# New slot tables for a fused embedding, attention and feed-forward kernel; a reordered prologue that puts one pair's queries into the output banks

## What was changed

FULL and FIRST get new slots for nearly all their items. In FULL the four xT items stand in slots 0 to 3 (3 to 6 before), and qa, q, ka and k of index 0 stand before the first proj. In FIRST the weight load stands in slot 20 (13 before) and its first reader, wabs, in slot 37 (22 before), and the late items (`c.`) and the LayerNorm of the next batch are mixed over slots 0 to 13. LAST stays. In PRE_ITEMS the row sums, the scale and the diagonals stand in front of the split and the placing of the keys. The queries of the second pair (p = 1) are placed in the two banks of `o_ps`, and those of the first pair in `m_ps`. `fold` reads them out (`placed`: VectorE the first pair, ScalarE the second) as soon as it has `q_col`, ahead of the rest of `fold`; the gather for batch 1 stands last. The engines that read the flag `wide` wait on a semaphore of their own, given in the middle of `fold`.

```diff
@@ FULL
-    3: [("xT", 0)], 4: [("xT", 1)], 5: [("xT", 2)], 6: [("xT", 3)], 7: [("proj", 0)], 8: [("proj", 1)],
-    9: [("proj", 2), ("proj", 3), ("store", 0)], 10: [("proj", 4), ("proj", 5), ("proj", 6)],
...
-    42: [("gelu", range(4, 8)), ("down", 2), ("v", 1), ("base", 0), ("stat", 1)],
...
-    59: [("gT", 7), ("split", ("q", 1))], 60: [("down", 7)], 61: [("stats", 1)], 63: [("norm", 1)],
+    0: [("xT", 0)], 1: [("xT", 1)], 2: [("xT", 2)], 3: [("xT", 3)], 4: [("qa", 0), ("q", 0)], 5: [("ka", 0)],
+    6: [("k", 0)], 7: [("proj", 0)], 8: [("proj", 1)], 9: [("proj", 2), ("proj", 3), ("store", 0)],
+    10: [("xsum", 0), ("proj", 4), ("proj", 5)], 11: [("proj", 6)], 12: [("proj", 7)],
+    13: [("rstd", 0), ("load", 0), ("qa", 1)], 14: [("xq", 0), ("q", 1), ("xq", 1)],
+    15: [("k", 1), ("absq", 0)], 16: [("xqT", 0), ("xq", 2), ("sq", 0), ("xqT", 1)], 17: [("qa", 2)],
+    18: [("q", 2)], 19: [("up", 0)], 20: [("up", 1), ("xq", 3)], 21: [("xqT", 2)], 22: [("xq", 4), ("xqT", 3)],
+    23: [("qrow", 0), ("up", 2), ("up", 3), ("gelu", range(0, 4)), ("gq", 0)],
+    24: [("k", 2), ("k", 3), ("xqT", 4)], 25: [("up", 4)], 26: [("gq", 1), ("gT", 0)], 27: [("qa", 3)],
+    28: [("xq", 5), ("sk", 0), ("q", 3), ("xq", 6)], 29: [("down", 0)], 30: [("xqT", 5), ("gq", 2)],
+    31: [("xqT", 6)], 32: [("gT", 1)], 33: [("up", 5), ("sq", 1)], 34: [("up", 6)], 35: [("gq", 3), ("fro", 0)],
+    36: [("xq", 7), ("gT", 2), ("diag", 0), ("base", 0)], 38: [("split", ("k", 0))],
+    39: [("scale", 0), ("stat", 0)], 40: [("fro", 1), ("sk", 1)], 42: [("xqT", 7), ("fold", 0)],
+    43: [("down", 1)], 44: [("up", 7), ("absq", 1)], 45: [("qrow", 1)],
+    46: [("diag", 1), ("split", ("q", 0)), ("v", 0), ("v", 1), ("v", 2), ("stat", 1), ("gelu", range(4, 8))],
+    47: [("gq", 4), ("down", 2)], 48: [("gT", 3), ("fold", 1)], 49: [("gT", 4)],
+    50: [("down", 3), ("stage", 0)], 52: [("gq", 5), ("split", ("k", 1))], 53: [("scale", 1)],
+    54: [("gq", 6), ("gather", 0), ("gT", 5)], 55: [("split", ("q", 1)), ("down", 4)], 56: [("gT", 6)],
@@ FIRST
-    0: [("c.qa", 2)], 1: [("c.q", 2)], 2: [("c.qa", 3)], 3: [("c.q", 3), ("c.sq", 1)],
-    4: [("c.absq", 1), ("c.ka", 2)], 5: [("c.k", 2), ("c.fro", 1), ("c.qrow", 1)],
-    6: [("stats", 0), ("c.ka", 3)], 7: [("c.k", 3), ("c.sk", 1)], 8: [("c.diag", 1)],
-    9: [("c.stat", 1), ("norm", 0), ("xT", 0), ("xT", 1)],
-    10: [("c.scale", 1), ("c.fold", 1), ("xT", 2), ("xT", 3)], 11: [("c.split", ("k", 1))],
-    12: [("c.split", ("q", 1))], 13: [("wload", 0), ("ka", 0)], 14: [("k", 0)], 16: [("qa", 0), ("q", 0)],
-    17: [("ka", 1)], 18: [("k", 1)], 19: [("qa", 1), ("sk", 0)], 20: [("q", 1)], 21: [("qa", 2), ("sq", 0)],
-    22: [("wabs", 0), ("q", 2)], 23: [("qa", 3), ("absq", 0)], 24: [("q", 3), ("wsum", 0)],
-    25: [("ka", 2), ("sq", 1)], 26: [("k", 2), ("wsum", 1)], 27: [("qrow", 0), ("ka", 3)],
-    28: [("k", 3), ("absq", 1)], 29: [("sk", 1)], 31: [("tern", 0), ("load", 0)], 32: [("xsum", 0)],
-    33: [("fro", 0)], 36: [("wT", 0), ("fro", 1)], 37: [("wT", 1), ("base", 0), ("diag", 0), ("qrow", 1)],
-    38: [("tern", 1), ("stat", 0)], 39: [("va", 0), ("scale", 0), ("fold", 0)], 40: [("v", 0)],
-    41: [("diag", 1)], 42: [("stat", 1), ("scale", 1)],
-    43: [("wT", 2), ("fold", 1), ("split", ("k", 0)), ("gather", 0)], 44: [("va", 1)], 45: [("v", 1)],
-    46: [("va", 2)], 47: [("v", 2)], 48: [("va", 3), ("split", ("q", 0))], 49: [("v", 3)],
-    50: [("wT", 3), ("stage", 0), ("stats", 1)], 52: [("norm", 1)],
-    58: [("split", ("k", 1)), ("split", ("q", 1))],
+    0: [("c.ka", 2), ("c.k", 2)], 1: [("c.qa", 2)], 2: [("c.q", 2), ("stats", 0)], 3: [("c.ka", 3)],
+    4: [("c.k", 3)], 5: [("c.qa", 3), ("norm", 0)], 6: [("c.q", 3)], 7: [("xT", 0), ("c.sq", 1)],
+    8: [("c.absq", 1), ("xT", 1)], 9: [("c.fro", 1), ("c.sk", 1), ("c.qrow", 1)],
+    10: [("c.diag", 1), ("xT", 2)], 11: [("c.scale", 1), ("xT", 3)], 12: [("c.stat", 1)],
+    13: [("c.fold", 1), ("c.split", ("k", 1)), ("qa", 0), ("c.split", ("q", 1))], 14: [("q", 0)],
+    16: [("qa", 1)], 17: [("q", 1), ("xsum", 0)], 18: [("qa", 2)], 19: [("q", 2)],
+    20: [("wload", 0), ("qa", 3)], 21: [("q", 3), ("absq", 0)], 22: [("qrow", 0)], 23: [("ka", 0)],
+    24: [("k", 0)], 25: [("ka", 1)], 26: [("load", 0), ("sq", 0), ("k", 1), ("sq", 1)], 27: [("ka", 2)],
+    28: [("k", 2)], 29: [("fro", 0)], 30: [("sk", 0), ("fro", 1), ("split", ("k", 0))], 31: [("base", 0)],
+    33: [("diag", 0)], 34: [("va", 0), ("absq", 1)], 35: [("v", 0)], 36: [("qrow", 1)],
+    37: [("wabs", 0), ("ka", 3)], 38: [("k", 3)], 39: [("stat", 0)], 40: [("va", 1), ("fold", 0)],
+    41: [("v", 1), ("sk", 1)], 42: [("wsum", 0)], 43: [("diag", 1), ("scale", 1), ("scale", 0)],
+    44: [("split", ("q", 0))], 45: [("split", ("k", 1))], 46: [("wsum", 1)], 47: [("stat", 1)],
+    48: [("tern", 0), ("va", 2)], 49: [("v", 2), ("stage", 0)], 50: [("gather", 0), ("va", 3), ("tern", 1)],
+    51: [("v", 3)], 52: [("wT", 0)], 53: [("fold", 1), ("wT", 1)], 54: [("wT", 2)],
+    55: [("split", ("q", 1)), ("wT", 3)], 58: [("stats", 1)], 59: [("norm", 1)],
@@ PRE_ITEMS
-                  ("split", ("k", 0), 1), *[("place", ("k", p, j), 1) for j in range(2) for p in range(2)],
-                  ("sk", 0, 1), ("v", 1, 1), ("qrow", 0, 1), ("v", 2, 1), ("scale", 0, 1), ("diag", 0, 1),
-                  ("v", 3, 1), ("stat", 0, 1), ("split", ("q", 0), 1), ("gather", 0, 1), ("fold", 0, 2),
-                  *[("place", ("q", p, j), 2) for j in range(2) for p in range(2)])
+                  ("sk", 0, 1), ("qrow", 0, 1), ("scale", 0, 1), ("diag", 0, 1), ("v", 1, 1),
+                  ("split", ("k", 0), 1), ("stat", 0, 1), *[("place", ("k", p, j), 1) for j in range(2) for p in range(2)],
+                  ("split", ("q", 0), 1), ("v", 2, 1), ("v", 3, 1),
+                  *[("place", ("q", 1, j), 2) for j in range(2)], *[("place", ("q", 0, j), 2) for j in range(2)],
+                  ("fold", 0, 2), ("placed", 0, 2), ("placed", 1, 2), ("gather", 0, 2))
@@ TensorE
+            def place_pair(arg, bank):
+
+                which, p, j = arg
+                w = 0 if which == "k" else 1
+                pe.wait_ge(setup_step, FILLS)
+                pe.wait_ge(part_ready, w + 1)
+                for c in range(2):
+                    last = nc.tensor.matmul(bank, place[:, w, c, p * P:(p + 1) * P].bitcast(F32R),
+                                            rings[w][c][:, j * HALF:(j + 1) * HALF].bitcast(F32R),
+                                            start=(c == 0), stop=(c == 1))
+                return last
+
...
-                u = base + first[it]
+                u = base + first.get(it, 0)
                 bank = m_ps[:, u % 2, :]
                 late = it[0].startswith(LATE)
                 name, arg, beta, key = named(it, b)
                 if name not in R_NAMES:
                     beta = b - 1
+                if arg == ("q", 1, 0) or arg == ("q", 1, 1):
+                    place_pair(arg, o_ps[:, arg[2], :]).then_inc(o_placed, 1)
+                    return
...
+                    else:
+                        pe.wait_ge(q_placed, og + 1)
...
-                pe.wait_ge(fold_ready, 2 * b + i + 1)
+                pe.wait_ge(wide_ready, 2 * b + i + 1)
...
-                    for p in range(PAIRS):
-                        freed(pe, ROUNDS[-1][1][("place", ("q", p, half))])
+                    freed(pe, ROUNDS[-1][1][("place", ("q", 0, half))])
+                    pe.wait_ge(q_placed, half + 1)
@@ ScalarE
-                elif name == "place" and arg[0:2] != ("q", 0):
+                elif name == "place" and arg[0] == "k":
                     which, p, j = arg
-                    dst = (kh if which == "k" else qh)[0]
-                    if which == "q":
-                        act.wait_ge(q_col_ready, 1)
                     act.wait_ge(setup_step, FILLS)
                     act.wait_ge(unit_full, u + 1)
-                    nc.scalar.activation(dst[:, p, j * HALF:(j + 1) * HALF], m_ps[:, u % 2, :], ACT.Identity,
-                                         bias=k_col[:] if which == "k" else q_col[:, p:p + 1])\
-                        .then_inc(free(u), 1)
+                    nc.scalar.activation(kh[0][:, p, j * HALF:(j + 1) * HALF], m_ps[:, u % 2, :], ACT.Identity,
+                                         bias=k_col[:]).then_inc(free(u), 1)
+                elif name == "placed":
+                    act.wait_ge(q_col_ready, 1)
+                    act.wait_ge(o_placed, arg + 1)
+                    nc.scalar.activation(qh[0][:, 1, arg * HALF:(arg + 1) * HALF], o_ps[:, arg, :], ACT.Identity,
+                                         bias=q_col[:, 1:2]).then_inc(q_placed, 1)
@@ SyncE, stage
+                    sp.wait_ge(q_placed, HALVES)
@@ VectorE
-                elif name == "place":
-                    which, p, j = arg
-                    V.tensor_scalar(qh[0][:, p, j * HALF:(j + 1) * HALF], bank, q_col[:, p:p + 1],
```

(32 more changed lines are left out.)

## The program it belongs to

```python
h = take(projection, x)                                  # [4, 1024, 256]
def attn(x):                                             # x = layernorm(h)
    q, k, v = split_heads(x @ W_qkv + b_qkv)
    q_row_2 = max_n(sum_d(abs(q))) ** 2                  # per head
    k_col_2 = max_d(sum_n(abs(k))) ** 2
    denom = sqrt(sum(q * q)) * max_d(sum_n(abs(x)))
    sim = -(q_row_2 - 2 * q @ k.T + k_col_2) / denom
    return merge_heads(softmax(sim) @ v) @ W_proj + b_proj
def bitlinear(x, W, b):                                  # ternary weights, 8-bit tokens
    w_scale = mean(abs(W)); x_scale = max(abs(x), -1)
    Wq = clip(round(W / w_scale), -1, 1) * w_scale
    xq = clip(round(x * 127 / x_scale), -128, 127) * x_scale / 127
    return xq @ Wq.T + b
h = h + attn(layernorm(h))
h = h + bitlinear(gelu(bitlinear(layernorm(h), W1, b1)), W2, b2)
```

## Where the time went without the edit

| | |
|---|---|
| median of 3 runs | 863.4 us (861.02 to 863.54) |
| profiled execution | 861.15 us, span 859.4 us |
| PE (TensorE matmul) busy | 736.0 us, 86% |
| ACT (ScalarE) busy | 563.3 us, 66% |
| DVE (VectorE) busy | 507.4 us, 59% |
| POOL (GpSimd) busy | 159.4 us, 19% |
| mean granted TensorE clock | 0.932 |

### One profiled run, no edit

One profiled execution on the slowest core, in us unless ns is written; L12 is line 12 of the kernel. 1 busy time (PEld: TensorE's weight loads), 2 busy tenths in 40 slices (PEclk: granted clock), 3 DMA queues, 4 the chain that ended last, 5 costly groups with the idle time before them and its releaser, 6 DMA issues.

```text
span 859.4 us, 12346 instructions
## 1 busy us (share of the span) xinstructions
PE 736.0 (86%) x4348; PEld 275.9 (32%) x4348; DVE 507.4 (59%) x1250; ACT 563.3 (66%) x584; POOL 159.4 (19%) x163
## 2 busy tenths in 40 slices
PE   1769797989997999999999999999899899955564
PEld 1332222333233333343333233433232223313232
DVE  6653824575513677868636887685046753704995
ACT  0216564867984677698876786897868889850331
POOL 5040030025101214071111140300102043002110
PEclk9989898999999999999999999999999899996655
DMA  3047087163846072726672635248556171011001
GB/s 105 12 126 110 8 262 126 23 105 120 154 126 108 2 113 60 112 55 158 136 147 64 98 74 81 47 114 147 124 110 99 26 143 31 15 36 52 1 0 50
DMA packets 31217, 74.75 MB, mean 87 GB/s; under 512 B 12452, under 2 KB 14116, under 8 KB 30636
## 3 DMA queue, kind: packets, MB, share of 16 engines
q1 hardware_dynamic: 26988, 64.43, 37.7%
q0 software_dynamic: 3072, 8.39, 3.5%
q10 hardware_dynamic: 1088, 1.05, 0.4%
HBM read 47.63 MB, written 21.76 MB: 81 GB/s over the span
## 4 chain that ended last, share of the span: by engine, by line
PE 52%; DVE 15%; ACT 12%; DMA 9%; issue 5%; SPq 4%; POOL 2%; DVEq 0%; ACTq 0%; POOLq 0%
PE o_ps L580 18%; PE s_ps L639 13%; ACT probs L715 8%; PE m_ps L489 5%; PE m_ps L536 4%; DMA sums<-o_sb 3%; DMA hid<-in_L_ffn_W 3%; DVE hid L1297 3%; PE m_ps L566 2%; PE m_ps L498 2%; DMA inv_dram<-sums 2%; PE m_ps L551 2%; PE m_ps L559 2%; ACT hid L701 1%; DMA parts_dram<-work 1%
## 5 line engine op out<-in xcount | busy, mean ns | idle before, releaser
L715 ACT ACTIVATE probs<-s_ps 128x1024 f32<-128x1024 f32 x512 | 491.7, 1023 | 165.4 <-PE s_ps L639 164.3
L580 PE MATMUL o_ps<-probs,vs 128*32 128x512 f32 x2048 | 277.6, 615 | 0.6 <-ACT probs L715 0.6
L639 PE MATMUL s_ps<-qh,kh 64*128 64x512 f32 x1024 | 215.4, 475 | 14.4 <-ACT probs L715 12.5
L639 PEld LDWEIGHTS s_ps<-qh,kh 64*128 64x128 f32 x1024 | 87.1, 188 | 183.2 <-ACT probs L715 146.9
L489 PE MATMUL m_ps<-xT,wqkv 128*128 128x512 f32 x128 | 70.9, 662 | 2.5 <-ACT xT L680 1.4
L580 PEld LDWEIGHTS o_ps<-probs,vs 128*32 128x32 f32 x2048 | 40.6, 108 | 82.7 <-issue 81.1
L1297 DVE SCALAR_TENSOR_TENSOR hid<-m_ps,sx,b_row 128x512 f32<-128x512 f32 x64 | 45.2, 745 | 17.6 <-PE m_ps L551 16.7
L946 POOL TENSOR_TENSOR h<-h,b_row 128x256 f32<-128x256 f32 x32 | 23.3, 729 | 168.3 <-DVE xq L1257 165.9
L536 PE MATMUL m_ps<-wp,attn 128*128 128x256 f32 x128 | 36.8, 431 | 19.9 <-POOL attn L962 19.9
L1118 DVE TENSOR_SCALAR qk<-m_ps,bqk 128x512 f32<-128x512 f32 x30 | 22.3, 747 | 45.5 <-PE m_ps L489 45.5
L953 POOL COPY vs<-vn 128x512 f32<-128x512 f32 x16 | 9.9, 621 | 198.3 <-PE o_ps L580 133.8
(11 more groups left out here) (147 smaller groups left out, 698.9 us busy)
## 6 DMA issues: line engine op xcount, KB each, us to landing
parts_dram<-work SPq DMA_DIRECT2D x32, 512.0 KB
qh<-parts_dram SPq DMA_DIRECT2D x90, 128.0 KB
kh<-parts_dram SPq DMA_DIRECT2D x30, 256.0 KB
attn<-o_sb SPq DMA_DIRECT2D x64, 64.0 KB, 2.4
a_div<-inv_dram SPq DMA_DIRECT2D x64, 64.0 KB
out_h<-h SPq DMA_DIRECT2D x4, 1024.0 KB, 8.1
kh<-parts_dram SPq DMA_DIRECT2D x30, 128.0 KB
kh<-parts_dram SPq DMA_DIRECT2D x30, 112.0 KB
```

Of the source, the lines that this page charges most:

```text
L580: last = nc.tensor.matmul(o_ps[32 * hh:32 * hh + 32, og % 2, :], vs[og // HALVES % 2][:, j, hh, :], probs[:, s % 2, hh, :], start=(j == 0) ...
L639: last = nc.tensor.matmul(s_ps[:, n % 2, a, :], kh[g % 2][r, p, j * P:(j + 1) * P], qh[g % 2][r, p, half * HALF:(half + 1) * HALF], start= ...
L715: nc.scalar.activation(probs[:, s % 2, 2 * p:2 * p + 2, :], s_ps[:, n % 2, :, :], ACT.Exp).then_inc(exp_done, 1)
```

## Forecast, written ahead of the run

TensorE was taken to set the pace, so tables gain only its idle time; the prologue is a VectorE-centred chain. Gains 4.5 + 8 + 3 less 4.5 give 11 us: 863.4 - 11 = 852.4, predicted 852.5 us, range 845 to 860.

## Timing with the edit

Faster: a run takes 4.8% less time than it did.

The changed kernel took 822.4 us (median of 4, 819.2 to 823.8), the kernel before 863.5 us in the same comparison: a ratio of 0.9515 with a 95% interval of 0.9469 to 0.9561, 41 us less. The forecast was 852.5 us with a range of 845 to 860 us.

What follows compares the result with a forecast made beforehand.

Steps and rivals of the forecast that it cites:

- the 4.5 us of new waits: Waits the change would add: batch 1's gather starts later, ternary weights made directly ahead of their transposes; about 4.5 us lost.
- neither removes nor shortens matmuls: From first slot to tail: moving items leaves matmuls unchanged, TensorE over 95% busy from 300 us on; only idle time gained.
- the two waits of 3.7 and 5.9 us: Round 0: TensorE's waits for normalised rows (3.7 us, mostly gone) and at the weight sum (5.9 us, gone); 8 us gained.
- distance: Round 0: 17 slots between weight load and reader, where 9 did; LayerNorm earlier, two slots ahead of the transposes.
- work put in front of the first proj hides 3 us: Rounds 1 to 3: first proj waits 8.0 us in all; work ahead of it in rounds 1 and 2 may hide 3 us.
- 3.8 us from four banks: Prologue: with four banks all query blocks are ready before q_col, scores follow one readout later; 3.8 us gained.
- 1 us from the statistics: Prologue: statistics use VectorE's 4.0 us idle gap before 45.20, for perhaps 1 us more.
- the late gather: Batch 1's gather starts later while its statistics are wanted in slot 2; part of about 4.5 us of added waiting.
- late ternary weights: Ternary weights are made directly ahead of their transposes; part of about 4.5 us of added waiting.
- The way to a slower kernel: VectorE falls behind at stacked slots, TensorE waits 6 us at each of three, gather 5 us: 871 us; slower 0.04.

## Afterwards

### Why the forecast had the direction right and the size wrong

The direction was right; 11 us were forecast and 41 us came. Three steps failed. The forecast held that moving an item never shortens a matmul, so that only idle time can be won. It sized the idle time of round 0 by its two longest waits. And it looked for the gain of the later rounds in the work ahead of the first proj, where most of it came, by the traces, from the transfers at the end of the round before. In the profiled executions, 42.0 us apart, round 0 gave 20.4 us in place of 8, rounds 1 to 3 gave 14.5 in place of 3, the prologue 6.8 in place of 4.5, and no round became longer by the 4.5 us of new waits that were set against this. The main cause is the new layout of the first round's table: put alone into the kernel before, it takes 862.0 to 834.6 us, 27.4 of the 41 us. The new prologue alone gives 7.7 us and the new FULL alone 6.8 us. The new layout of the first round works by keeping TensorE supplied: its time without work in round 0 fell from 16.2 to 1.8 us, and its busy time by another 6.0 us, as the granted clock rose from 0.94 to 0.99 on average.

- **TensorE sets the pace in the rounds; moving an item "neither removes nor shortens matmuls", so only its idle time can be won.** The first half stood, with one misreading: TensorE was over 95% busy in two of the three long stretches from 300 us on, and 149.89 of 160 us, 94%, in the third. The second half was a step that failed. A long wait can cost twice: while it lasts, and in the matmuls behind it, which then run at 1.2 GHz in place of 2.4. In the kernel before the granted clock was 0.50 from 93.6 to 100.4 us and from 141.4 to 148.2 us, right in and behind the two long waits. When TensorE was given matmuls during the first of them, the clock in the same stretch was 1.00. The Trainium skill, "TensorE: Matmul & The Clock Gate", Part 1, says: "the default state is throttled, and activity releases the throttle"; the run with the added matmuls agrees. The profile before showed it already: a mean granted clock of 0.84 from 80 to 100 us and 0.93 from 100 to 150 us. The prediction gave it no term, while the busy time fell by 6.0 us in round 0 and by 15.7 us over the whole span.
- **Round 0: the two waits of 3.7 and 5.9 us go, 8 us.** The waits went as forecast, but the term was far too small; the round gave 20.4 us. With both waits removed alone (weights' reader five slots later, LayerNorm earlier, one transpose item to a slot) round 0 took 167.5 in place of 179.15 us, and the program 848.2 in place of 861.6 us. 4.8 us of these 11.7 us are busy time, thus the clock. The other 8.7 us were for the most part shorter stalls: in the kernel before eight more slots of round 0 took 0.5 to 2.6 us longer than the usual 2.7 us, which the prediction didn't add up. All the idle time of the round was 16.2 us and could be read from one row of windows.
- **The wait moves with VectorE's work, not with distance alone.** Transposes shifted two slots later, but next to the fold and the splits, still waited, in slots that took 4.2 and 6.1 us. The prediction gave distance as the reason; what counted as well was that VectorE had no heap of work between.
- **Rounds 1 to 3: work put in front of the first proj hides 3 us.** This gave the wrong cause for most of what happened, and was a step that failed. The rounds gave 14.5 us, and 6.2 us of it in round 3, whose table did not change. 11.2 us of the 14.5 lie in slots 7 and 8, where the first proj stands: 6.1 us in round 1, 1.3 in round 2 and 3.8 in round 3. With the last splits alone moved four slots earlier in FULL (and five in FIRST), the program took 856.1 in place of 861.6 us, and slots 7 and 8 of round 3 took 6.0 in place of 9.4 us. Their 1 MB had stood in the transfer queue ahead of the row sums, which then landed 7.3 us after issue in place of 2.1 us. The Trainium skill, "DMA: Bandwidth & Descriptors", section on queues, rings and completion order, has it that within one queue each DMA engine takes its descriptors in ring order; the 7.3 against 2.1 us agree. The other 2.5 us of round 3 lie in slots 29 to 31, where the granted clock was halved before and not after, with the same table: luck of the two profiled executions (see the last section). In round 1 the new FIRST alone shortened slot 7 from 8.4 to 4.4 us, the new FULL alone to 7.6 us, and both together to 2.7 us. That transfers are the cause there too is read from the traces: the run with the last splits five slots earlier left slot 7 at 8.3 us, as the splits then stood ahead of another small write that the sums wait behind. The attention rows are ready 17.9 us after the round's start with the new FIRST (22.1 before). TensorE asks for them after 16.5 us with the old FULL, where it then waits 1.6 us, and after 19.4 us with the new one, where it doesn't. So the work in front hid 1.6 us of that wait.
- **Prologue: 3.8 us from four banks and 1 us from the statistics.** The trace shows 6.8 us. From `q_col` to the first scores it was 4.73 us and is 1.32 us, so the banks gave 3.4 us, near the forecast; the scores followed two readouts and not one. `q_col` itself came 3.1 us earlier, not 1 us. VectorE's gap of 4.0 us remained for the greater part (3.44 us), but it now lies behind the statistics and the query split, so the chain to `q_col` has less left after it. That term was mis-sized. The shares are read from the traces; neither part was run alone.
- **New waits of 4.5 us.** The two that were named, for the late gather and the late ternary weights, did not come: TensorE's only named wait in round 0 is 1.5 us in all, on the exponentials, and the slots from 1 to 6 take 2.7 us each. Rounds 1 and 2 got one of 2.9 us each at the statistics, for which the prediction had no row, with the clock halved behind it. That these 5.8 us are near the 4.5 is luck. Both rounds still ended faster.

The way to a slower kernel that the prediction named, that heaps of items in slot 13 of FIRST and slot 46 of FULL make TensorE wait 6 us each, was not seen. Slot 13 took 2.7 us. Slot 46 takes 8.5 to 8.7 us, but the kernel before has the same 8.5 us in slot 42, where the same four GELUs stood.

What stays open: which of the remaining items of FIRST give which part of the last 7.5 us of idle time in round 0 (9.3 us with the two long waits removed, 1.8 us with the new FIRST) was not tried. Single rounds scatter: in the six profiled kernels with the old FULL, round 2 took 177.6 to 182.7 us and round 3 took 154.7 to 158.9 us. A difference of one round between two traces is good to some 4 us only, unless it lies in slots that the change explains.

### What to carry to other kernels

Where one engine sets the pace, take its whole time without work per stage (length minus busy) as the most that a new order can win of idle time, not the sum of the few longest waits, and add what the granted clock shows behind each long wait. An item that waits for a load or a result holds up everything behind it on its in-order engine, here the bank reads of VectorE and through them TensorE; it belongs where the operand has long landed and no other heap of work stands next to it. Look at the transfer queue at the end of a stage too: a large write that nobody needs yet, issued ahead of a small one that the next stage waits for, costs the next stage.

### What the runs showed of the hardware that was not expected

The clock doesn't fall after every wait of one length. Slot 28 of round 3 takes 8.5 us in both kernels (four GELUs, during which TensorE has little to do), with the same table and the same items. In the kernel before the granted clock behind it was halved, in the kernel after it was not:

```profile
672.50:680.60 8.10, 5.35 (x30) 1.42 (x26) 6.34 (x12) 8.04 (x8) 0.00 (x0) 1.00 0.04 12
680.70:687.50 6.80, 6.40 (x32) 2.17 (x32) 6.49 (x17) 4.58 (x6) 0.73 (x1) 0.50 0.01 4
```

```profile
640.60:647.00 6.40, 5.34 (x40) 1.95 (x42) 6.05 (x15) 6.14 (x7) 0.73 (x1) 1.00 0.01 3
```

TensorE's longest wait in the slot was 2.4 us before and 2.0 us after, but that doesn't decide it: of the seven profiled kernels in which it was 2.4 us, four had the halved clock behind it and three did not. The three slots behind it took 3.1, 3.0 and 2.4 us before and 2.0, 2.0 and 2.1 us after, 2.5 us less in all for the same work. The rows are windows, of the slot and of what comes behind it before the change, and of what comes behind it after.

A wait of 2.9 us was enough as well: behind each of the two new ones, in rounds 1 and 2 of the kernel after, the granted clock was 0.50.

A transfer of 16 KB can hold its issuer long. At the end of round 0 SyncE waited for the write of the inverses 9.2 us in the kernel before, where no split was issued ahead of it, 12.0 us in the kernel after, with 1 MB of splits right ahead, and 16.2 us with the last splits moved to slot 53, with 2 MB right ahead. The 9.2 us come without any split; what they are spent on was not tried.
